# Row sums through a 65th weight column, and the last eight chunks by halves of the batch, in an fp32 row-normalised product

## Chip, cores and metric

One core of a Trainium2 chip (trn2). The metric is the device time of one execution in microseconds. The kernel before: median 142.11 us over 3 runs (142.04 to 142.53).

## What is computed

`r_inputs` X is 1024 x 12500 (the batch by the buckets), `embeddings` E is 12500 x 64, all fp32:

```
out = jnp.matmul(inputs, embeddings)
s = jnp.sum(inputs, axis=-1, keepdims=True)
out = jnp.where(s > 0, out / s, jnp.zeros_like(out))
```

The result is 1024 x 64. The inputs are 54.4 MB and each is used once.

## The kernel before

The host transposes X and puts E beside it: a row of `packed` is one bucket, with 1024 values of the batch and 64 of the embedding. 128 buckets, one on each partition, are a **chunk**; there are 98 (97 of 128 rows, the last of 96 with padding). Transfers are by tiles: 22 of four chunks, then 3 of two and 4 of one (SIZES, line 9). They go to a ring of 9 slots. The SyncE queue (SP) issues all of them in order (line 121); from the tenth on it first waits until TensorE and VectorE are done with the slot (lines 118, 119).

**Product.** For each chunk TensorE multiplies twice (`multiply`, line 134): the weights are the 64 columns of E, the moving operand is one half of the batch, 512 columns. Half 0 goes to PSUM partitions 0 to 63 of `acc`, half 1 to partitions 64 to 127 of the same bank. All 98 chunks accumulate there.

**Row sums.** In each body tile VectorE adds three of the four chunks into `wide_sum` (line 182); from tile 17 on it adds chunk by chunk into `tail_sum` (line 193). The fourth chunk of a tile goes through TensorE with a weight block of 32 columns of ones (`sum_rows`, line 143), in four groups of 32 output partitions. `wide_sum` follows in the same way after tile 18, `tail_sum` ahead of the last chunk (line 161), the last chunk itself at the end (line 164).

**End.** ScalarE copies the product in two parts (line 226), TensorE turns them (line 170), VectorE turns the sums (line 200), takes the reciprocals (line 203), scales (line 213) and copies where the sum is positive (line 218). The two output transfers go out from the SP queue and from the ScalarE queue (lines 125, 228).

Of the kernel before, what the change touches and what calls it, by code (L numbers as in the profile page):

```python
# [4 lines left out]
P = 128  # L5
CHUNK_TILE = 4
BODY = 22
WIDE = 17
SIZES = [CHUNK_TILE] * BODY + [2] * 3 + [1] * 4
LAST_ROWS = 96  # L10
SLOTS = 9
ROWS_PADDED = P * (sum(SIZES) - 1) + LAST_ROWS


def rec_kernel(nc: bass.Bass, packed: bass.AP, out: bass.AP):
    fp32 = mybir.dt.float32
    u32 = mybir.dt.uint32
    ALU = mybir.AluOpType
    AX = mybir.AxisListType
# [3 lines left out]
    DIM, HALF = 64, 512  # L23
    BATCH = 2 * HALF
    WIDTH = BATCH + DIM
    QUAD = 32
    GROUPS = P // QUAD
    BLOCKS = BATCH // P
    C = CHUNK_TILE
    ADDED = C - 1  # L30
    TILES = len(SIZES)
    LAST = TILES - 1
    FLUSH_AFTER = WIDE + 1

    ctx = ExitStack()
    with ctx:  # L36
# [9 lines left out]
        ring = [sb(f"ring{i}", [P, C, WIDTH]) for i in range(SLOTS)]  # L46
        wide_sum = sb("wide_sum", [P, ADDED, BATCH])
        tail_sum = sb("tail_sum", [P, BATCH])
        ones = sb("ones", [P, QUAD])
        ident = sb("ident", [P, P])  # L50
        turned = sb("turned", [P, BLOCKS * QUAD])
        inverse = sb("inverse", [P, BLOCKS])
        positive = sb("positive", [P, BLOCKS], u32)
        acc_sb = sb("acc_sb", [P, HALF])
        scaled = sb("scaled", [P, BLOCKS, DIM])
        result = sb("result", [P, BLOCKS, DIM])

        acc = ps("acc", [P, HALF])
        sum_ps = ps("sum_ps", [P, 512])[:, 0:BLOCKS * QUAD]
        flip = [ps(f"flip{f}", [P, 512])[:, 0:HALF // 2] for f in range(2)]  # L60

        landed = [sem(f"landed{i}") for i in range(SLOTS)]
        multiplied = sem("multiplied")
        wide_added = sem("wide_added")
        tail_added = sem("tail_added")
# [4 lines left out]
        product_ready = sem("product_ready")  # L70
        sums_ready = sem("sums_ready")
        acc_copied = sem("acc_copied")
        flipped = sem("flipped")
        sums_turned = sem("sums_turned")
# [7 lines left out]
        def slot(n):  # L82
            return ring[n % SLOTS]

        def wait_landed(eng, n):
            eng.wait_ge(landed[n % SLOTS], 16 * (n // SLOTS + 1))  # L86

        def rows_of(n):
            return LAST_ROWS if n == LAST else P

        def summed_by_pe(n):
            if n < BODY:
                return C - 1
            return 1 if n in (BODY + 1, BODY + 2) else None

        def added(n):
            return [c for c in range(SIZES[n]) if c != summed_by_pe(n)] if n != LAST else []


        def wide_count(n):
            return n

        def tail_count(n):
            return sum(len(added(m)) for m in range(WIDE, n + 1)) - 1

        def wait_added(eng, n):
            if n < WIDE:
                eng.wait_ge(wide_added, wide_count(max(n, 1)))  # L110
            else:
                eng.wait_ge(tail_added, tail_count(n))

        @block.sync
        def _(sp):
            for n in range(TILES):
# [3 lines left out]
                at, k, size = P * sum(SIZES[:n]), rows_of(n), SIZES[n]  # L120
                sp.dma_start(slot(n)[0:k, 0:size, :],  # L121
                             packed[at:at + k * size, :].rearrange("(p c) w -> p c w", c=size)
                             ).then_inc(landed[n % SLOTS], 16)
            sp.wait_ge(result_ready, 1)
            sp.dma_start(out[:, 0:HALF // 2], result[:, 0:BLOCKS // 2, :].rearrange("p j d -> p (j d)")
                         ).then_inc(stored, 16)
            sp.wait_ge(stored, 32)

        @block.tensor
        def _(pe):  # L130
            def multiply(n, c):
                k = rows_of(n)
# [6 lines left out]
            def sum_rows(x, first=False, last=False):  # L139
                k = x.shape[0]  # L140
                by_group = x.rearrange("p (h u g i) -> p g u h i", h=2, g=GROUPS, i=QUAD)
                for g in range(GROUPS):
                    mm = nc.tensor.matmul(sum_ps[QUAD * g:QUAD * (g + 1), :], ones[0:k], by_group[:, g],  # L143
                                          start=first, stop=last)
                return mm

            pe.wait_ge(ones_ready, 1)
            for n in range(LAST):
                wait_landed(pe, n)
                for c in range(SIZES[n]):  # L150
                    mm = multiply(n, c)
                c = summed_by_pe(n)
                if c is not None:
                    mm = sum_rows(slot(n)[:, c, 0:BATCH], first=n == 0)
                mm.then_inc(multiplied, 1)
                if n == FLUSH_AFTER:
                    pe.wait_ge(wide_added, wide_count(WIDE - 1))
                    for c in range(ADDED):
                        sum_rows(wide_sum[:, c, :])
            pe.wait_ge(tail_added, tail_count(LAST - 1))  # L160
            sum_rows(tail_sum[:])
            wait_landed(pe, LAST)
            multiply(LAST, 0).then_inc(product_ready, 1)
            sum_rows(slot(LAST)[0:LAST_ROWS, 0, 0:BATCH], last=True).then_inc(sums_ready, 1)
            pe.wait_ge(ident_ready, 1)
            for f in range(2):
                pe.wait_ge(acc_copied, f + 1)
                for u in range(2):
                    at = P * (2 * f + u)
                    mm = nc.tensor.transpose(flip[f][:, P * u:P * (u + 1)], acc_sb[:, at:at + P], ident[:])  # L170
                mm.then_inc(flipped, 1)

        @block.vector
        def _(dve):
            for n in range(1, WIDE):
                if n == 1:
                    wait_landed(dve, 0)
                else:
                    dve.wait_ge(wide_added, wide_count(n - 1))
                wait_landed(dve, n)  # L180
                before = slot(0)[:, 0:ADDED, 0:BATCH] if n == 1 else wide_sum[:]
                nc.vector.tensor_tensor(wide_sum[:], before, slot(n)[:, 0:ADDED, 0:BATCH],  # L182
                                        ALU.add).then_inc(wide_added, 1)
            done = 0
            for n in range(WIDE, LAST):
                wait_landed(dve, n)
                for c in added(n):
                    if n == WIDE and c == 0:
                        continue
                    if done:  # L190
                        dve.wait_ge(tail_added, done)
                    before = tail_sum[:] if done else slot(WIDE)[:, 0, 0:BATCH]
                    nc.vector.tensor_tensor(tail_sum[:], before, slot(n)[:, c, 0:BATCH],  # L193
                                            ALU.add).then_inc(tail_added, 1)
                    done += 1

            dve.wait_ge(sums_ready, 1)
            nc.vector.transpose(turned[:], sum_ps).then_inc(sums_turned, 1)  # L200
            dve.wait_ge(sums_turned, 1)
            sums = turned[:].rearrange("p (j q) -> p j q", q=QUAD)[:, :, 0]
            nc.vector.reciprocal(inverse[:], sums).then_inc(scale_ready, 1)  # L203
            nc.vector.tensor_scalar(positive[:], sums, 0.0, None, ALU.is_gt).then_inc(scale_ready, 1)  # L204

            def over_block(t, b):
                return t[:, b].unsqueeze(2).broadcast_to((P, BLOCKS // 2, DIM))

            dve.wait_ge(scale_ready, 2)
            parts = [slice(0, BLOCKS // 2), slice(BLOCKS // 2, BLOCKS)]  # L210
            for f, b in enumerate(parts):
                dve.wait_ge(flipped, f + 1)
                nc.vector.tensor_tensor(scaled[:, b, :], flip[f].rearrange("p (j d) -> p j d", d=DIM),  # L213
                                        over_block(inverse, b), ALU.mult).then_inc(scaled_ready, 1)
# [46 lines left out]
```

## Time and profile before

| | |
|---|---|
| median of 3 runs | 142.11 us |
| the profiled execution | 141.97 us, its span 140.2 us |
| granted TensorE clock, mean | 0.993 |
| TensorE busy (matmuls) | 109.0 us, 628 instructions |
| TensorE weight loads | 31.9 us, 628 |
| VectorE busy | 81.6 us, 44 |
| DMA | 54.81 MB, mean 391 GB/s over the span |

An instruction's line is that of kernel.py. Busy time of an engine is the time in which at least one of its instructions runs; matmuls overlap one another, so the mean length of one, times their number, is more than the busy time. "Idle before" is the time in which the engine stood still ahead of the instructions named, with what released them. The granted clock is that of TensorE, 1.00 for 2.4 GHz.

### The profile page before, as it was taken

Reading aid. Unit: us, or ns where it says so; the run is one execution under the profiler, and the core shown is the slowest. Engines: PE = TensorE matmul, PEld = TensorE weight load, DVE = VectorE, ACT = ScalarE, POOL = GpSimd, SP = SyncE. Lnnn points to the kernel's source line nnn. Section 1 sums busy time; section 2 is a strip of 40 time slices with the busy share of each in tenths; the row PEclk is TensorE's granted clock in tenths of the full one; section 3 lists DMA queues with packets and bytes.
Section 4 is the critical chain, followed back from the end, with each engine's and each line's share of the span. In section 5 each row is a group of like instructions: output and inputs, shape, how many; then the busy total and the mean of one; then the engine's idle time right before and its main releaser. Section 6 shows DMA issues by size and latency. Waiting matters only on the chain.

```text
span 140.2 us, 1419 instructions
## 1 busy us (share of the span) xinstructions
PE 109.0 (78%) x628; PEld 31.9 (23%) x628; DVE 81.6 (58%) x44; ACT 1.9 (1%) x3; POOL 1.2 (1%) x8
## 2 busy tenths in 40 slices
PE   0019999979779878878878977977979977999880
PEld 0003222312212312312321321321323321232120
DVE  0000747746746846846845945945655955998633
ACT  3000000000000000000000000000000000000010
POOL 3000000000000000000000000000000000000000
PEclk9999999999999999999999999999999999999997
DMA  5999999999999999999999999999999999999302
GB/s 149 407 447 417 432 437 427 442 412 442 417 432 432 422 437 422 417 442 422 427 432 422 442 422 417 437 417 447 417 417 447 412 442 395 420 417 381 93 0 75
DMA packets 4438, 54.81 MB, mean 391 GB/s; under 512 B 496, under 2 KB 752, under 8 KB 1232
## 3 DMA queue, kind: packets, MB, share of 16 engines
q1 hardware_dynamic: 4288, 54.59, 92.7%
q10 hardware_dynamic: 144, 0.13, 0.3%
q8 instruction: 5, 0.08, 0.2%
q14 instruction: 1, 0.01, 0.0%
HBM read 54.45 MB, written 0.26 MB: 390 GB/s over the span
## 4 chain that ended last, share of the span: by engine, by line
DMA 85%; PE 8%; DVE 4%; issue 1%; SPq 0%; DVEq 0%
DMA ring<-in_packed_dram 85%; PE acc L134 6%; DVE wide_sum L182 2%; PE sum_ps L143 2%; DVE tail_sum L193 1%; PE flip L170 0%; DVE scaled L213 0%; DVE result L218 0%; SPq L121 0%; DVEq L36 0%; DVE positive L204 0%; DVEq L86 0%; SPq L110 0%
## 5 line engine op out<-in xcount | busy, mean ns | idle before, releaser
L134 PE MATMUL acc<-ring 128*64 128x512 f32 x392 | 92.7, 614 | 27.1 <-DMA ring<-in_packed_dram 27.1
L182 DVE TENSOR_TENSOR wide_sum<-wide_sum,ring 128x3072 f32<-128x3072 f32 x15 | 50.4, 3358 | 27.6 <-DMA ring<-in_packed_dram 27.6
L134 PEld LDWEIGHTS acc<-ring 128*64 128x64 f32 x392 | 26.6, 140 | 81.9 <-issue 54.0
L193 DVE TENSOR_TENSOR tail_sum<-tail_sum,ring 128x1024 f32<-128x1024 f32 x20 | 24.5, 1225 | 9.6 <-DMA ring<-in_packed_dram 8.9
L143 PE MATMUL sum_ps<-ring,ones 128*32 128x256 f32 (+1 forms) x200 | 16.0, 391 | 0.0
L182 DVE TENSOR_TENSOR wide_sum<-ring 128x3072 f32<-128x3072 f32 x1 | 3.4, 3358 | 15.0 <-DMA ring<-in_packed_dram 15.0
L143 PEld LDWEIGHTS sum_ps<-ring,ones 128*32 128x32 f32 (+1 forms) x200 | 3.9, 108 | 20.3 <-issue 20.3
L226 ACT COPY acc_sb<-acc 128x256 f32<-128x256 f32 x2 | 0.6, 376 | 133.2 <-PE acc L134 133.2
L193 DVE TENSOR_TENSOR tail_sum<-ring 128x1024 f32<-128x1024 f32 x1 | 1.2, 1226 | 1.8 <-DMA ring<-in_packed_dram 1.8
L200 DVE STREAM_TRANSPOSE turned<-sum_ps 128x256 f32<-128x256 f32 x1 | 0.5, 451 | 2.3 <-PE sum_ps L143 2.3
L143 PE MATMUL sum_ps<-wide_sum,ones 128*32 128x256 f32 x24 | 1.5, 379 | 0.0
L226 ACT ACT_TABLE_LOAD x1 | 1.3, 1283 | 0.7 <-PEq L253 0.7
L143 PEld LDWEIGHTS sum_ps<-wide_sum,ones 128*32 128x32 f32 x24 | 0.8, 110 | 0.5
L143 PE MATMUL sum_ps<-tail_sum,ones 128*32 128x256 f32 x8 | 0.6, 391 | 0.2 <-DVE tail_sum L193 0.2
L213 DVE TENSOR_TENSOR scaled<-flip,inverse 128x256 f32<-128x256 f32 x2 | 0.8, 420 | 0.0
L218 DVE COPY_PREDICATED result<-positive,scaled 128x256 f32<-128x256 uint32 x2 | 0.8, 436 | 0.0
L170 PE MATMUL flip<-ident,acc_sb 128*128 128x128 f32 x4 | 0.6, 280 | 0.0
L235 POOL MEMSET result<- 128x512 f32 x1 | 0.5, 528 | 0.0
L170 PEld LDWEIGHTS flip<-ident,acc_sb 128*128 128x128 f32 x4 | 0.4, 142 | 0.5 <-issue 0.4
L143 PEld LDWEIGHTS sum_ps<-tail_sum,ones 128*32 128x32 f32 x8 | 0.2, 108 | 1.1 <-DVE tail_sum L193 1.1
L237 POOL TENSOR_SCALAR_AFFINE_SELECT ident<-ident 128x128 f32<-128x128 f32 x1 | 0.3, 293 | 0.0
L203 DVE RECIPROCAL inverse<-turned 128x8 f32<-128x8 f32 x1 | 0.2, 203 | 0.0
(7 smaller groups left out, 0.8 us busy)
## 6 DMA issues: line engine op xcount, KB each, us to landing
ring<-in_packed_dram SPq DMA_DIRECT2D x22, 2176.0 KB, 42.1
ring<-in_packed_dram SPq DMA_DIRECT2D x3, 1088.0 KB, 37.3
ring<-in_packed_dram SPq DMA_DIRECT2D x3, 544.0 KB, 27.3
ring<-in_packed_dram SPq DMA_DIRECT2D x1, 408.0 KB, 19.8
out_dram<-result SPq DMA_DIRECT2D x1, 128.0 KB, 1.8
out_dram<-result ACTq DMA_DIRECT2D x1, 128.0 KB, 1.8
```

The lines of the kernel that those rows point to most:

```text
L134: mm = nc.tensor.matmul(acc[DIM * h:DIM * (h + 1), :], slot(n)[0:k, c, BATCH:WIDTH], slot(n)[0:k, c, HALF * h:HALF * (h + 1)], start=n == ...
L143: mm = nc.tensor.matmul(sum_ps[QUAD * g:QUAD * (g + 1), :], ones[0:k], by_group[:, g], start=first, stop=last)
L170: mm = nc.tensor.transpose(flip[f][:, P * u:P * (u + 1)], acc_sb[:, at:at + P], ident[:])
L182: nc.vector.tensor_tensor(wide_sum[:], before, slot(n)[:, 0:ADDED, 0:BATCH], ALU.add).then_inc(wide_added, 1)
L193: nc.vector.tensor_tensor(tail_sum[:], before, slot(n)[:, c, 0:BATCH], ALU.add).then_inc(tail_added, 1)
L200: nc.vector.transpose(turned[:], sum_ps).then_inc(sums_turned, 1)
L203: nc.vector.reciprocal(inverse[:], sums).then_inc(scale_ready, 1)
L213: nc.vector.tensor_tensor(scaled[:, b, :], flip[f].rearrange("p (j d) -> p j d", d=DIM), over_block(inverse, b), ALU.mult).then_inc(scaled ...
L218: nc.vector.copy_predicated(result[:, b, :], over_block(positive, b), scaled[:, b, :]).then_inc(result_ready, 1)
L226: nc.scalar.copy(acc_sb[:, half], acc[:, half]).then_inc(acc_copied, 1)
L235: nc.gpsimd.memset(result[:], 0.0).then_inc(result_zeroed, 1)
L237: nc.gpsimd.affine_select(out=ident[:], in_=ident[:], compare_op=ALU.not_equal, fill=1.0, base=0, pattern=[[-1, P]], channel_multiplier=1) ...
```

## The change

The weights of a chunk are now 65 columns, the 64 of E and one of ones, so that the row sums come out as the 65th row of the product. The strips of ones are set once by POOL, in all buffers; the transfers leave them alone, and the weights are read with a stride of 4 (or of the number of chunks in the buffer). The sums on VectorE and the matmuls with 32 columns of ones are gone. Each half of the batch has a PSUM bank of its own, on partitions 0 to 64: `left_acc` and `early_acc`.

The order: first a chunk of 84 rows alone, then 21 tiles of four chunks through a ring of 6 slots, then tiles of 2, 2 and 1 in buffers of their own. The last eight chunks are loaded and multiplied for the left half of the batch first (four transfers of two chunks), then for the right half (transfers of 2, 2, 2, 1, 1 chunks). When the whole chunks are done, the right half's product so far (`early_acc`) is copied by ScalarE and carried through an identity matmul into two new banks of 256 columns each, `third_acc` and `fourth_acc`, where the right half of the last eight chunks is added. The left half is copied, turned, scaled and stored while the right half is still being multiplied. ScalarE copies the third quarter and VectorE the fourth. Both output transfers are issued by SP.

```
+BODY = 21
+SLOTS = 6
+EDGE_HEAD = [1]
+EDGE_TAIL = [2, 2, 1]
+GROUP = 8
+FIRST_ROWS = BUCKETS % P
+PIECES_LEFT = [2, 2, 2, 2]
+PIECES_RIGHT = [2, 2, 2, 1, 1]
...
+    M = DIM + 1
...
+            for n in range(BODY):
                 if n >= SLOTS:
                     sp.wait_ge(multiplied, n - SLOTS + 1)
-                    wait_added(sp, n - SLOTS)
...
+                sp.dma_start(ring[n % SLOTS][:, 0:body[n][3]], source(body[n])).then_inc(landed[n % SLOTS], 16)
+            for i in range(HEAD, len(edges)):
+                load_edge(i)
+            for i in range(len(left)):
+                sp.dma_start(left_x[:, left_at(i):left_at(i) + left[i][3]], source(left[i])
+                             ).then_inc(left_landed[i], 16)
+            for i in range(len(right)):
+                sp.dma_start(right_x[:, right_at(i):right_at(i) + right[i][3]], source(right[i])
+                             ).then_inc(right_landed[i], 16)
...
-                for h in range(2):
-                    mm = nc.tensor.matmul(acc[DIM * h:DIM * (h + 1), :], slot(n)[0:k, c, BATCH:WIDTH],
-                                          slot(n)[0:k, c, HALF * h:HALF * (h + 1)],
-                                          start=n == 0 and c == 0, stop=n == LAST)
...
+            def weights(buf, rows, chunks, at, c):
+                return buf[0:rows, at:at + M * chunks].rearrange("p (m c) -> p m c", c=chunks)[:, :, c]
+
+            def multiply_whole(buf, rows, chunks, first=False, last=False):
+                for c in range(chunks):
+                    w = weights(buf, rows, chunks, chunks * BATCH, c)
+                    nc.tensor.matmul(left_acc, w, buf[0:rows, c * BATCH:c * BATCH + HALF], start=first, stop=False)
+                    mm = nc.tensor.matmul(early_acc, w, buf[0:rows, c * BATCH + HALF:(c + 1) * BATCH],
+                                          start=first, stop=last and c == chunks - 1)
                 return mm
...
+            for i in range(len(left)):
+                pe.wait_ge(left_landed[i], 16)
+                for k in range(PIECES_LEFT[i]):
+                    c = left_at(i) // HALF + k
+                    mm = nc.tensor.matmul(left_acc, weights(left_x, P, GROUP, GROUP * HALF, c),
+                                          left_x[:, c * HALF:(c + 1) * HALF], start=False,
+                                          stop=i == len(left) - 1 and k == PIECES_LEFT[i] - 1)
+                if i == 0:
+                    pe.wait_ge(ident_ready, 1)
+                    pe.wait_ge(early_copied, 1)
+                    nc.tensor.matmul(third_acc, ident[:], early_sb[:, 0:QUARTER], start=True, stop=False)
+                    nc.tensor.matmul(fourth_acc, ident[:], early_sb[:, QUARTER:HALF], start=True, stop=False)
+            mm.then_inc(left_ready, 1)
+            for i in range(len(right)):
+                pe.wait_ge(right_landed[i], 16)
+                for k in range(PIECES_RIGHT[i]):
...
+                    third = nc.tensor.matmul(third_acc, w, right_x[:, c * HALF:c * HALF + QUARTER],
+                                             start=False, stop=last)
+                    fourth = nc.tensor.matmul(fourth_acc, w, right_x[:, c * HALF + QUARTER:(c + 1) * HALF],
+                                              start=False, stop=last)
+                if i == 1:
+                    pe.wait_ge(left_copied, 1)
+                    to_batch_major(left_flip, 0, left_sb).then_inc(left_turned, 1)
+            third.then_inc(right_ready, 1)
+            fourth.then_inc(right_ready, 1)
+            pe.wait_ge(third_copied, 1)
+            to_batch_major(right_flip, 0, third_sb)
+            pe.wait_ge(fourth_copied, 1)
+            to_batch_major(right_flip, 2, fourth_sb).then_inc(right_turned, 1)
...
+            dve.wait_ge(result_zeroed, 1)
+            scale(left_flip, left_turned, 0)
+            dve.wait_ge(right_ready, 2)
+            nc.vector.tensor_copy(fourth_sb[:], fourth_acc).then_inc(fourth_copied, 1)
+            scale(right_flip, right_turned, 1)
...
+            for i, e in enumerate(edges):
+                nc.gpsimd.memset(edge[i][:, e[3]:e[3] + e[1]], 1.0)
+            nc.gpsimd.memset(left_x[:, GROUP * (HALF + DIM):GROUP * (HALF + M)], 1.0)
+            for i in range(SLOTS):
+                mm = nc.gpsimd.memset(ring[i][:, C * (BATCH + DIM):C * (BATCH + M)], 1.0)
+            mm.then_inc(ones_ready, 1)
```

## Rows read from the trace of the kernel before

**Rows 1.** The page: busy time by engine; DMA share in 40 slices, tenths.

```profile
PE 109.0 (78%) x628; PEld 31.9 (23%) x628; DVE 81.6 (58%) x44; ACT 1.9 (1%) x3; POOL 1.2 (1%) x8
...
DMA  5999999999999999999999999999999999999302
```

**Rows 2.** Stretch 15 to 120 us: busy by engine, granted clock, DMA share, GB/s.

```profile
15.00:120.00 105.00, 88.41 (x524) 26.03 (x522) 68.30 (x28) 0.00 (x0) 0.00 (x0) 1.00 1.00 427
```

**Rows 3.** The chain that ended last, shares of the span by engine.

```profile
DMA 85%; PE 8%; DVE 4%; issue 1%; SPq 0%; DVEq 0%
```

**Rows 4.** Timeline, one tile: start us, us, engine, line, operation, count, idle.

```profile
61.79 3.65 PE L134 MATMUL acc<-ring 128*64 128x512 f32 x16 [0.97 <-DMA ring<-in_packed_dram]
65.38 0.64 PE L143 MATMUL sum_ps<-ring,ones 128*32 128x256 f32 x8
66.99 3.65 PE L134 MATMUL acc<-ring 128*64 128x512 f32 x16 [0.97 <-DMA ring<-in_packed_dram]
```

**Rows 5.** Timeline of all engines, the end.

```profile
134.05 1.08 PE L134 MATMUL acc<-ring 96*64 96x512 f32 x4
...
135.18 0.65 ACT L226 COPY acc_sb<-acc 128x256 f32<-128x256 f32 x2 [133.16 <-PE acc L134]
...
138.00 0.37 ACTq L228 DMA_DIRECT2D out_dram<-result  x1
```

**Rows 6.** Timeline cut at 61.795, 62.005, 62.277; loads; groups: busy, mean ns.

```profile
61.79 0.64 PE L134 MATMUL acc<-ring 128*64 128x512 f32 x1 [0.97 <-DMA ring<-in_packed_dram]
...
61.79 0.65 PE L134 MATMUL acc<-ring 128*64 128x512 f32 x2 [0.97 <-DMA ring<-in_packed_dram]
...
61.79 1.07 PE L134 MATMUL acc<-ring 128*64 128x512 f32 x3 [0.97 <-DMA ring<-in_packed_dram]
...
62.27 0.14 PEld L134 LDWEIGHTS acc<-ring 128*64 128x64 f32 x2 [0.29 <-issue]
...
L134 PE MATMUL acc<-ring 128*64 128x512 f32 x388 | 91.7, 614 | 27.1 <-DMA ring<-in_packed_dram 27.1
...
L218 DVE COPY_PREDICATED result<-positive,scaled 128x256 f32<-128x256 uint32 x2 | 0.8, 436 | 0.0
L213 DVE TENSOR_TENSOR scaled<-flip,inverse 128x256 f32<-128x256 f32 x2 | 0.8, 420 | 0.0
L226 ACT COPY acc_sb<-acc 128x256 f32<-128x256 f32 x2 | 0.6, 376 | 133.2 <-PE acc L134 133.2
```

**Rows 7.** The transposes: timeline cut at 135.84, and whole; weight loads.

```profile
135.69 0.41 PE L170 MATMUL flip<-ident,acc_sb 128*128 128x128 f32 x2
...
135.69 0.63 PE L170 MATMUL flip<-ident,acc_sb 128*128 128x128 f32 x4
...
L170 PEld LDWEIGHTS flip<-ident,acc_sb x4: 140/141/144, 135.7 to 135.9; 128*128 128x128 f32 x4
```

**Rows 8.** VectorE's sums, groups by line: count, busy us, mean ns.

```profile
L182 DVE TENSOR_TENSOR wide_sum<-wide_sum,ring 128x3072 f32<-128x3072 f32 x15 | 50.4, 3358 | 27.6 <-DMA ring<-in_packed_dram 27.6
...
L193 DVE TENSOR_TENSOR tail_sum<-tail_sum,ring 128x1024 f32<-128x1024 f32 x20 | 24.5, 1225 | 9.6 <-DMA ring<-in_packed_dram 8.9
```

**Rows 9.** The first tile (timeline), and the stretch 9.87 to 14.95.

```profile
9.90 6.33 PE L134 MATMUL acc<-ring 128*64 128x512 f32 x16 [9.90 <-DMA ring<-in_packed_dram]
10.78 0.26 PEld L134 LDWEIGHTS acc<-ring 128*64 128x64 f32 x2 [0.58 <-issue]
...
15.04 0.26 PEld L134 LDWEIGHTS acc<-ring 128*64 128x64 f32 x2 [0.59 <-issue]
...
9.87:14.95 5.08, 5.05 (x12) 1.64 (x14) 0.00 (x0) 0.00 (x0) 0.00 (x0) 1.00 0.98 422
```

**Rows 10.** Timeline: row sums, then the next tile's first load.

```profile
122.52 0.64 PE L143 MATMUL sum_ps<-ring,ones 128*32 128x256 f32 x8
123.09 0.20 PEld L134 LDWEIGHTS acc<-ring 128*64 128x64 f32 x4 [0.41 <-issue]
```

**Rows 11.** The stretch 132 to 133 us, the last data.

```profile
132.00:133.00 1.00, 0.78 (x4) 0.20 (x4) 0.80 (x1) 0.00 (x0) 0.00 (x0) 1.00 0.05 22
```

More of the change, by code:

```diff
@@ L5, with layout, add @@
 P = 128
+BUCKETS = 12500
+BATCH = 1024
+DIM = 64
+HALF = BATCH // 2
 CHUNK_TILE = 4
[L7 to L12, printed above, removed]
+BODY = 21
[6 more added lines that the diff above has]
+PIECES_RIGHT = [2, 2, 2, 1, 1]
+def layout():
+    parts, at = [], 0
+    def add(name, chunks, rows, width):
+        nonlocal at
+        parts.append((name, chunks, rows, width, at))
+        at += rows * width
+    for c in EDGE_HEAD:
+        add("edge", c, FIRST_ROWS, c * (BATCH + DIM))
+    for _ in range(BODY):
+        add("body", CHUNK_TILE, P, CHUNK_TILE * (BATCH + DIM))
+    for c in EDGE_TAIL:
+        add("edge", c, P, c * (BATCH + DIM))
+    for i, c in enumerate(PIECES_LEFT):
+        add("left", c, P, c * HALF + (GROUP * DIM if i == 0 else 0))
+    for c in PIECES_RIGHT:
+        add("right", c, P, c * HALF)
+    return parts, at
 def rec_kernel(nc: bass.Bass, packed: bass.AP, out: bass.AP):
@@ L18, in rec_kernel @@
     ALU = mybir.AluOpType
[L19 to L28, printed above, removed]
-    C = CHUNK_TILE
[L30 to L33, printed above, removed]
+    M = DIM + 1
+    C = CHUNK_TILE
+    QUARTER = HALF // 2
+    parts, _ = layout()
+    edges = [p for p in parts if p[0] == "edge"]
+    body = [p for p in parts if p[0] == "body"]
+    left = [p for p in parts if p[0] == "left"]
+    right = [p for p in parts if p[0] == "right"]
+    HEAD = len(EDGE_HEAD)
     ctx = ExitStack()
@@ L102, in wide_count, with source, left_at @@
[L102 to L112, printed above, removed]
+        def source(p):
+            _, _, rows, width, at = p
+            return packed[at:at + rows * width].rearrange("(p w) -> p w", w=width)
+        def left_at(i):
+            return sum(PIECES_LEFT[i + 1:]) * HALF
@@ L114, in _, with right_at, load_edge @@
+        def right_at(i):
+            return sum(PIECES_RIGHT[:i]) * HALF
         @block.sync
         def _(sp):
-            for n in range(TILES):
+            def load_edge(i):
+                _, _, rows, width, _ = edges[i]
+                sp.dma_start(edge[i][0:rows, 0:width], source(edges[i])).then_inc(edge_landed[i], 16)
+            for i in range(HEAD):
+                load_edge(i)
+            for n in range(BODY):
                 if n >= SLOTS:
                     sp.wait_ge(multiplied, n - SLOTS + 1)
-                    wait_added(sp, n - SLOTS)
[L120 to L123, printed above, removed]
@@ L127, in _ @@
+            for i in range(len(right)):
+                sp.dma_start(right_x[:, right_at(i):right_at(i) + right[i][3]], source(right[i])
+                             ).then_inc(right_landed[i], 16)
+            for half in range(2):
+                sp.wait_ge(result_ready, half + 1)
+                sp.dma_start(out[:, 4 * half * DIM:4 * (half + 1) * DIM],
+                             result[:, 4 * half:4 * half + 4, :].rearrange("p j d -> p (j d)")).then_inc(stored, 16)
             sp.wait_ge(stored, 32)
@@ L145, in sum_rows, with to_batch_major @@
+            def to_batch_major(flip, first_block, product_sb):
+                for u in range(product_sb.shape[1] // P):
+                    at = M * (first_block + u)
+                    mm = nc.tensor.transpose(flip[:, at:at + M], product_sb[:, P * u:P * (u + 1)], ident[:])
                 return mm
             pe.wait_ge(ones_ready, 1)
[L148 to L171, printed above, removed]
+            for i in range(HEAD):
+                pe.wait_ge(edge_landed[i], 16)
+                multiply_whole(edge[i], edges[i][2], edges[i][1], first=i == 0)
@@ L184, in _ @@
[L184 to L195, printed above, removed]
@@ L199, in _ @@
[L199 to L207, printed above, removed]
@@ L221, in _ @@
         @block.scalar
         def _(act):
-            act.wait_ge(product_ready, 1)
-            for f in range(2):
-                half = slice(HALF // 2 * f, HALF // 2 * (f + 1))
-                nc.scalar.copy(acc_sb[:, half], acc[:, half]).then_inc(acc_copied, 1)
-            act.wait_ge(result_ready, 2)
-            act.dma_start(out[:, HALF // 2:HALF], result[:, BLOCKS // 2:BLOCKS, :].rearrange("p j d -> p (j d)")
-                          ).then_inc(stored, 16)
+            act.wait_ge(early_ready, 1)
```

165 lines of the change are left out of this document (93 added, 72 removed).

## The prediction

> **What bounds the kernel now.** The page comes first. TensorE is busy for 78% of the span, VectorE for 58%, the DMA engines for nine tenths or more of nearly every slice, at 427 GB/s over the 105 us in the middle [rows 1, 2]. The chain that ended last is 85% transfers into the ring [rows 3]. So TensorE's busy share is high and still not what ends the kernel. One tile of four chunks in mid-kernel says how much room there is: its 16 matmul instructions take 3.65 us, the 8 of the row sums 0.64 us (0.57 to the next start), then TensorE is idle 0.97 us until the next tile lands, 5.20 us after the last [rows 4]. TensorE needs some 4.2 of every 5.20 us; transfers set the pace with a margin of a fifth. VectorE's 3.36 us sum per tile lies beside this. The tail is short, but none of it is hidden: last product matmul ends 135.13, end of span 140.2 [rows 5].
>
> **What one matmul instruction costs** is the number on which everything hangs, and the mean of 614 ns [rows 6] does not give it, because the instructions overlap. A tile has 4 chunks x 2 halves = 8 matmuls in the program and 16 in the trace, so each fp32 matmul is two instructions. Cut at three points, the timeline shows how they run [rows 6]: the first ends at 61.79 + 0.64; with the second, the end is 61.79 + 0.65; the third is in by 62.277, with two weight loads from 62.27. So the instructions run two at a time, almost together, one for the batch half that goes to PSUM partitions 0 to 63 and one for 64 to 127, and a pair takes 0.43 us. A chunk is two pairs, 0.86 us. Each instruction is thus 512 columns in 0.43 us, and it gets a neighbour for nothing because its weights are 64 columns wide and the other one's output lies in the other half of the partitions.
>
> Is 0.43 us what one costs when it has no neighbour? The final transposes are the only matmuls here that fill all output partitions, one at a time: two of 128 columns cover 0.41 us, four 0.63 us, so each step is 0.11 us [rows 7]. Four times 0.11 is 0.44 us for 512 columns. That is the same price without a neighbour.
>
> **The change, part by part.**
>
> *Ones in the weights.* The weights of a chunk become 65 columns. The output takes partitions 0 to 64 for either batch half, so the two halves no longer lie in separate halves of the array. I take it that they then run one after the other. A chunk is 2 halves x 2 instructions x 0.43 = 1.72 us in place of 0.86. What it removes from TensorE (row sums: 8 instructions, 0.57 us per tile) does not make that up: a tile goes from 4.2 to 16 x 0.43 = 6.87 us, while its data take 5.20 us. TensorE becomes the bound. VectorE's sums go, 75 us in their two large groups [rows 8], and gain nothing: they lay beside the path, but for the last of them, 1.2 us behind the last data but one; TensorE now sets the end in any case.
>
> *The head.* The first transfer is the 84-row chunk (0.37 MB); TensorE does it while the first full tile is still coming. The first tile lands at 9.87 us now [rows 9]; 0.37 MB at 427 GB/s more is 0.86 us, so body work starts at 10.7 us. SP issues one DMA more ahead of the tile, and POOL sets eleven small strips of ones; both are done while the first transfers run.
>
> *The clock at the start.* In the first tile the first matmul starts at 9.90 and the weight loads come in twos, six of these from 10.78 to 15.04: 0.85 us apart, twice the later 0.43 [rows 9], although the window row gives a granted clock of 1.00. That spacing is what the lower level (1.2 of 2.4 GHz) gives. The six steps from 9.90 to 15.04 lose 0.425 each, 2.6 us in all, after an idle TensorE. Now these are hidden in the wait for data; in the new kernel they are on the path. Bounds: 0 (the short burst on the 84-row chunk already raises the clock) to 3.0 (a seventh step). I take 2.6, what the rows have.
>
> *Body, tail chunks, left half.* 21 tiles x 6.87 = 144.3; five chunks x 1.72 = 8.6; left half of eight chunks, 8 x 0.86 = 6.9. Slots fall from 9 to 6, and SP waits on TensorE alone: each tile is asked for five tiles (34 us) ahead; when transfers outrun TensorE this costs nothing. From the issue of the last tile on, at the end of tile 14 (about 116 us), SP waits for nothing: 9.4 MB are left, 22 us at 427 GB/s, so all data lie in SBUF by about 141 us. The order left first, then right, was meant for data that land last; here no piece is waited for.
>
> *Right half.* 8 chunks x 2 quarters x 2 instructions of 256 columns: half of 0.43, 0.215 us each, so 6.9 us. Upper bound from the row sums: 8 such instructions, four at a time, take 0.57 us, or 0.285 per step at most [rows 10]; 32 x 0.07 = 2.2 us more.
>
> *Early product through identity.* Four instructions of 256 columns, 0.9 us. ScalarE's copy of 512 columns, 0.65 us as the two of 256 together [rows 5], is hidden behind the first left piece (1.72 us). Without that cover it would cost about 0.7.
>
> *Left transposes.* At most 4 x 0.11 = 0.4 us. The copy, the scaling and the first output lie beside the right half.
>
> *After the last matmul.* Now: 135.13 to 140.2, that is 5.1 us with the sums of the last chunk (0.57) between. Then, from a last end T: copies of third and fourth quarter on ScalarE and VectorE at once, T + 0.05 to T + 0.47 (a copy of 256 is a mean 0.38 us [rows 6]; for VectorE out of PSUM I take the 0.42 of its scaling [rows 6]); transposes to T + 0.9; reciprocal to scaling 0.28, so T + 1.2; scaling 0.42 and predicated copy 0.43, T + 2.1; output issue and landing as now, 138.00 to 140.2, 2.2 us: T + 4.3. A gain of 0.8.
>
> **Sum.** 10.7 + 2.6 + 144.3 + 8.6 + 6.9 + 0.9 + 6.9 + 0.4 = 181.3 us; the drain of the last instruction (0.59 long against 0.43 apart) 0.16; tail 4.3: span 185.7 against 140.2. The profiled execution took 141.97 us, 1.8 more than its span; with that, 187.5 us. It was 0.14 us under the median of 142.11, less than I can resolve. No weight load is counted: a load of 140 ns runs under the matmul before it [rows 6].
>
> **Rivals.**
>
> *A: one instruction alone is cheaper than a pair (faster).* The pair would share something (reading or writing), and each alone would take 0.215 us for 512 columns. Then a tile takes 3.4 us, transfers stay the bound, and the changed tail counts. The point from which this decides is 5.20 / 16 = 0.325 us per instruction; below it the kernel is bound by transfers. Data end at about 132.9 us as now (22 GB/s in the last window [rows 11]), one chunk of right half 0.5, tail 4.3: span 137.7, time 139.5 us. For it: the trace holds no 512-column matmul without a neighbour. Against it: the transposes, which pay 0.11 us per 128 columns alone, and the row sums, which run four at a time and pay at most 0.285 us for 256 columns, no more per column than the pairs but for the changes of shape between them: four abreast are no dearer than two. In a sentence of its own: the Trainium skill, page "TensorE: Matmul & The Clock Gate", section Back-to-back issue gap, says that in a long stream matmuls of 512 columns come every 131 ns rather than the 216 of an isolated one; scaled to the two-pass instruction here that is an estimate of 0.26 us, on rival A's side of the point. By that rule the trace disagrees: streams here keep 0.43 us over a whole tile. Chance 5%.
>
> *B: weight loads come out into the open.* There are 412 instructions with a load each; a load in full would add 0.14 us, 58 us in all: 245 us. The weights are read with a stride of 4 or 8 elements, which no row shows, and a load that takes over 0.43 us would not fit under a matmul. Against it: the transposes, whose loads of 140 ns for 128 full-width columns run at 0.11 us per step [rows 7]. The Trainium skill, same page, Part 3, The mechanism, says that a weight load overlaps matmuls in flight only when its row group differs; here every load and every matmul uses all 128 rows, and the rows show them overlapped. Chance 4%. A small part of it (10 to 20 ns an instruction) would be 4 to 8 us, and is in the range.
>
> *C: the halves still overlap.* If 65 columns did not keep the two halves apart, the tile would take 3.4 us and the result would be A's; I hold it with A.
>
> **How the numbers follow.** Forecast, TensorE bound at 0.43 us per instruction: 89%. A: 5%. B: 4%. Between them, some other limit near the old time: 2%. Low end: no clock loss (2.6) and data 1 us sooner, 183.9, so 183.5. High end: right half 2.2, and up to 18 ns on each instruction, 7.4: 197. The measurement can tell about 0.5% from no change. Faster by more than that 0.05, within it 0.01, slower 0.94.
>
> **What would show it.** Right: matmuls of 512 columns 0.43 us apart singly; TensorE busy over 90% of the span and the head of the chain; about 6.87 us per tile; transfers at some 325 GB/s after the ring has filled and finished near 141 us, 40 us ahead of the end; SP waiting on TensorE. Wrong: any idle time of TensorE on data in the body, a spacing under 0.33 us (A), gaps filled by weight loads (B), or a tail with waits for left or right pieces.

## The result, and the profile after

The changed kernel takes 185.30 us (median of 4 runs, 184.94 to 185.88) against 142.07 us: 1.306 times the time before, 95% interval 1.298 to 1.314. The forecast was 187.5 us, in a range of 183.5 to 197. The profiled execution took 185.88 us with a span of 184.1.

The page, the rows that answer to [rows 1, 3]. In the second row PE and in the rows DMA and GB/s each digit or number is one fortieth of the span; the last row is the chain that ended last:

```profile
span 184.1 us, 937 instructions
...
PE 174.9 (95%) x420; PEld 79.8 (43%) x420; DVE 2.6 (1%) x9; ACT 2.8 (2%) x4; POOL 1.4 (1%) x18
...
PE   0799999999999999999999999999999999999992
...
DMA  6999999999999999999789889799993000000000
GB/s 208 431 427 439 431 435 431 424 424 420 424 424 443 439 427 435 401 337 424 253 295 401 299 284 409 250 422 420 415 409 150 0 4 0 0 0 0 0 28 28
...
PE 93%; DMA 4%; DVE 1%; SPq 0%; issue 0%
```

TensorE and transfers have changed places. TensorE executes 420 matmul instructions instead of 628 and yet is busy for 174.9 us instead of 109.0; the chain that ended last is 93% TensorE, where it was 85% transfers. The DMA engines are full for half of the span, then uneven, then silent for the last quarter: all data lie in SBUF 40 us before the end. VectorE has gone from 81.6 to 2.6 us, which bought nothing.

The timeline of TensorE in mid-kernel, cut at 61.2, answers to [rows 4, 6]; the first row is the left half of a chunk, the second the start of its right half:

```profile
60.07 1.02 PE L163 MATMUL left_acc<-ring 128*65 128x512 f32 x2
60.93 0.59 PE L164 MATMUL early_acc<-ring 128*65 128x512 f32 x1
```

Two instructions of one half begin at 60.07 and last together 1.02 us (0.43 apart, the second 0.59 long); only then, at 60.93, does the other half begin. Before, the other half began with the first [rows 6]. A chunk takes 1.72 us instead of 0.86.

Windows of the changed kernel, columns as in [rows 2]:

```profile
20.00:80.00 60.00, 60.00 (x141) 27.25 (x140) 0.00 (x0) 0.00 (x0) 0.00 (x0) 1.00 1.00 427
85.00:124.00 39.00, 39.00 (x92) 17.69 (x91) 0.00 (x0) 0.00 (x0) 0.00 (x0) 1.00 0.88 334
140.00:175.00 35.00, 35.00 (x91) 16.06 (x90) 0.00 (x0) 1.16 (x2) 0.00 (x0) 1.00 0.01 2
```

The first is deceptive if read alone: transfers at 427 GB/s and full DMA engines, exactly as when they were the bound. They are only running ahead into the six slots. Once these are full, at about 85 us, the rate falls to 334 GB/s, which is what TensorE eats: 2.23 MB per 6.87 us is 324. TensorE is busy for the whole of all three windows; that, not the DMA share, tells the bound here. The list of waits says the same from the queue's side: SP waited 106.2 us for TensorE, 15 times, before it could issue a tile.

```profile
SPq L140 <- PE early_acc L164: 106.2, 15, 14.9
```

The start and the end, from the timeline (answering to [rows 5, 9]):

```profile
4.28 1.94 PE L163 MATMUL left_acc<-edge 84*65 84x512 f32 x2 [4.28 <-DMA edge<-in_packed_dram]
...
9.34 1.98 PE L163 MATMUL left_acc<-ring 128*65 128x512 f32 x2 [1.42 <-DMA ring<-in_packed_dram]
...
14.53 1.07 PE L164 MATMUL early_acc<-ring 128*65 128x512 f32 x2
...
15.01 0.20 PEld L163 LDWEIGHTS left_acc<-ring 128*65 128x65 f32 x1 [0.26 <-issue]
15.44 1.02 PE L163 MATMUL left_acc<-ring 128*65 128x512 f32 x2
```

```profile
164.79 1.88 PE L192 MATMUL left_acc<-left_x 128*65 128x512 f32 x4
...
172.52 0.59 PE L207 MATMUL third_acc<-right_x,left_x 128*65 128x256 f32 x2
...
172.96 0.59 PE L209 MATMUL fourth_acc<-right_x,left_x 128*65 128x256 f32 x2
...
179.30 0.59 PE L209 MATMUL fourth_acc<-right_x,left_x 128*65 128x256 f32 x2
```

The first tile starts at 9.34. Its first instructions are half pace (two of them last 1.98 us, later 1.02) until 15.01, where the weight loads begin to come 0.43 us apart: eight starts, seven steps, from 9.34. The left half of the last eight chunks starts at 164.79, the right half at 172.52, the last matmul ends at 179.30 + 0.59 = 179.89, and 4.2 us follow.

### The profile page after: what moved, and what is told of

It is laid out like the page before. It is cut to its first block, busy times and chain, and to the rows that moved or that the text cites. A ratio compares the mean times of both kernels' runs of the same rounds, so it can differ in the third digit from the quotient of the medians.

```text
span 184.1 us, 937 instructions
## 1 busy us (share of the span) xinstructions
PE 174.9 (95%) x420; PEld 79.8 (43%) x420; DVE 2.6 (1%) x9; ACT 2.8 (2%) x4; POOL 1.4 (1%) x18
## 4 chain that ended last, share of the span: by engine, by line
PE 93%; DMA 4%; DVE 1%; SPq 0%; issue 0%
PE left_acc L163 43%; PE early_acc L164 42%; DMA ring<-in_packed_dram 4%; PE left_acc L192 4%; PE third_acc L207 2%; PE fourth_acc L209 2%; SPq L133 0%; DVE result L236 0%; DVE scaled L232 0%; PE third_acc L198 0%; DVE fourth_sb L243 0%; PE fourth_acc L199 0%; PE right_flip L171 0%; PE left_flip L171 0%; DVE inverse L229 0%
## 5 line engine op out<-in xcount | busy, mean ns | idle before, releaser
L163 PE MATMUL left_acc<-ring 128*65 128x512 f32 x168 | 87.6, 604 | 1.4 <-DMA ring<-in_packed_dram 1.4
L164 PE MATMUL early_acc<-ring 128*65 128x512 f32 x168 | 86.7, 598 | 0.0
L163 PEld LDWEIGHTS left_acc<-ring 128*65 128x65 f32 x168 | 32.7, 195 | 42.8 <-issue 39.7
L164 PEld LDWEIGHTS early_acc<-ring 128*65 128x65 f32 x168 | 32.8, 195 | 40.9 <-issue 40.9
L163 PE MATMUL left_acc<-edge 128*65 128x512 f32 (+1 forms) x12 | 7.0, 672 | 4.3 <-DMA edge<-in_packed_dram 4.3
L192 PE MATMUL left_acc<-left_x 128*65 128x512 f32 x16 | 7.2, 592 | 0.0
L164 PE MATMUL early_acc<-edge 128*65 128x512 f32 (+1 forms) x12 | 7.0, 670 | 0.0
L207 PE MATMUL third_acc<-right_x,left_x 128*65 128x256 f32 x16 | 4.8, 383 | 0.0
L209 PE MATMUL fourth_acc<-right_x,left_x 128*65 128x256 f32 x16 | 4.8, 379 | 0.0
L192 PEld LDWEIGHTS left_acc<-left_x 128*65 128x65 f32 x16 | 3.2, 197 | 3.4 <-issue 3.3
```

Source lines behind the costliest of these rows:

```text
L163: nc.tensor.matmul(left_acc, w, buf[0:rows, c * BATCH:c * BATCH + HALF], start=first, stop=False)
L164: mm = nc.tensor.matmul(early_acc, w, buf[0:rows, c * BATCH + HALF:(c + 1) * BATCH], start=first, stop=last and c == chunks - 1)
L192: mm = nc.tensor.matmul(left_acc, weights(left_x, P, GROUP, GROUP * HALF, c), left_x[:, c * HALF:(c + 1) * HALF], start=False, stop=i == l ...
L207: third = nc.tensor.matmul(third_acc, w, right_x[:, c * HALF:c * HALF + QUARTER], start=False, stop=last)
L209: fourth = nc.tensor.matmul(fourth_acc, w, right_x[:, c * HALF + QUARTER:(c + 1) * HALF], start=False, stop=last)
```

## Experiments

In the edits a line with - is the changed kernel (or the kernel named), one with + the experiment. Ratios are to the kernel before, measured on the same chip in the same rounds.

### Is it the 65th column, or where the output lies?

**w64_serial**: 64 weight columns, no ones and no wait for them. Row sums are left out: the division takes a product column in their place, so the result is not the one wanted.

```
-    M = DIM + 1
+    M = DIM
...
-                sums, products = by_block[:, :, DIM], by_block[:, :, 0:DIM]
+                sums, products = by_block[:, :, 0], by_block[:, :, 0:DIM]
```

> The changed kernel with 64 weight columns in place of 65: the ones column and its row sums are left out (the division takes a product column in their place), all else as it is, both halves of the batch still on PSUM partitions 0 to 63. Theory 1 (two matmuls run together only when they write different halves of the partitions): instructions stay 0.43 us apart one by one, 6.87 us per tile, time within 0.5 us of the changed kernel, about 185 us. Rival (the 65th column itself, by making the weights wider than half the array or by its loads, is what costs): pairs come back, transfers set the pace, 137 to 145 us.

Measured 186.44 us, ratio 1.315 (1.313 to 1.318). Taking the wide weights away brings no pair back: in its timeline, as above, the next half starts 0.86 us after the one before.

```profile
59.20 1.02 PE L163 MATMUL early_acc<-ring 128*64 128x512 f32 x2
60.06 1.02 PE L162 MATMUL left_acc<-ring 128*64 128x512 f32 x2
```

So it is not the width of the weights as such. It came out 1.1 us above the changed kernel's first measurement, more than the 0.5 expected; beside a repeat of the changed kernel, further down, the two are 0.2 us apart.

**w64_paired**: w64_serial, and the right half moves to the other partitions, with its copy and its identity; the row sums are left out here too.

```
-        early_acc = ps("early_acc", [P, 512])[0:M, :]
+        early_acc = ps("early_acc", [P, 512])[M:2 * M, :]
...
-        early_sb = sb("early_sb", [M, HALF])
+        early_sb = sb("early_sb", [P, HALF])[M:2 * M, :]
```

> The kernel of w64_serial with one thing more: the right half's product accumulates on PSUM partitions 64 to 127 instead of 0 to 63 (and its copy and identity stay there); the row sums are left out here too. The last eight chunks stay unpaired. Theory 1: the body runs in pairs, 3.5 us of TensorE per tile, and is bound by transfers at 5.2 us per tile; the last eight chunks in halves cost TensorE 0.86 us per half chunk where their data take 0.61, so it ends TensorE-bound, at 123.5 (first left piece) + 6.9 + 0.9 + 6.9 + 0.4 = 138.7, tail 4.3, span 143, time 145 us. Rival (separate banks, strided weights or the order of the instructions prevent overlap): no pairs, 185 us.

Measured 145.18 us, ratio 1.025 (1.023 to 1.026); the sum said 145. The timeline in mid-kernel:

```profile
63.55 0.59 PE L162 MATMUL left_acc<-ring 128*64 128x512 f32 x1
63.55 0.19 PEld L162 LDWEIGHTS left_acc<-ring 128*64 128x64 f32 x1 [0.23 <-issue]
63.55 0.59 PE L163 MATMUL early_acc<-ring 128*64 128x512 f32 x1
63.55 0.19 PEld L163 LDWEIGHTS early_acc<-ring 128*64 128x64 f32 x1
63.97 0.59 PE L162 MATMUL left_acc<-ring 128*64 128x512 f32 x1
```

Both halves begin at 63.55, the next pair at 63.97. One slice of partitions, with weights, strides, banks and order the same, is worth 41 us. The edit says only where a product is written; what that sets inside TensorE no run shows. The tail of this kernel shows the same fact from the other side: the last eight chunks, unpaired, run behind their data (0.86 us of TensorE for 0.61 us of transfer), which is why this kernel, with no row sums at all, is still slower than the one before.

**before_unpaired**: the same in the kernel before, which has unstrided weights and keeps its row sums. ScalarE copies four pieces at the end in place of two.

```
-        acc = ps("acc", [P, HALF])
+        acc = [ps(f"acc{h}", [P, HALF])[0:DIM] for h in range(2)]
...
-                    mm = nc.tensor.matmul(acc[DIM * h:DIM * (h + 1), :], slot(n)[0:k, c, BATCH:WIDTH],
+                    mm = nc.tensor.matmul(acc[h], slot(n)[0:k, c, BATCH:WIDTH],
```

> The kernel before with its two product matmuls of a chunk on the same PSUM partitions, 0 to 63 of two banks (ScalarE puts the second half on partitions 64 to 127 when it copies). Weights stay 64 columns, unstrided; row sums stay. Theory 1 (only the place of the output decides whether two run together): 16 x 0.43 + 0.57 + 0.1 = 7.5 us per tile; 9.9 + clock 2.6 + 22 x 7.5 + 10 chunks x 1.72 + other sums 4 + tail 5: span 204, time 203 to 207 us. Rival (something in the changed kernel other than the partitions, as its strided weights, took the pairs away there): 142 us, pairs at 0.43.

Measured 206.86 us, ratio 1.456 (1.451 to 1.461). A tile takes 7.58 us, in which the sixteen product instructions come one by one:

```profile
72.81 7.08 PE L134 MATMUL acc<-ring 128*64 128x512 f32 x16
79.82 0.64 PE L143 MATMUL sum_ps<-ring,ones 128*32 128x256 f32 x8
80.39 7.08 PE L134 MATMUL acc<-ring 128*64 128x512 f32 x16
```

This is [rows 4] with 7.08 in place of 3.65. It also prices what the change does get right: with no pairs in either, the changed kernel is 21 us faster (206.9 to 185.7), and the row sums on TensorE, 7.58 - 6.87 = 0.7 us in each of 22 tiles, are about 15 of these. What makes up the other 6 stays open.

### The start

**warm_start**: matmuls on constant data, read by nobody, so that TensorE is busy from 1.1 us.

```
+            def warm(count):
+                for _ in range(count):
+                    nc.tensor.matmul(warm_acc, warm_x[:, 0:P], warm_x[:], start=True, stop=True)
+
+            pe.wait_ge(warm_ready, 1)
+            warm(3)
...
+            warm(4)
```

> The changed kernel with matmuls on constant data that nobody reads ahead of the first chunk (3) and between it and the first tile (4), 128 weights by 256 columns each, so that TensorE is busy from about 1.3 us on. Theory (the first tile runs at half pace because TensorE stood idle before it; six steps of 0.854 and one of 0.476 us cost 2.7 us): the first tile's instructions come 0.43 us apart from the start, and the time falls by 2.0 to 2.7 us, to about 182.8. Rival (the slow stretch belongs to the first 15 us of an execution, or to first use of the banks, whatever ran before): steps of 0.85 us until about 15 us as before, time unchanged or up to 1 us longer.

Measured 183.65 us, ratio 1.299 (1.294 to 1.303), against 185.30 and, repeated, 185.74 for the changed kernel: 1.7 to 2.1 us less, at the low edge of what was expected. Those two were measured on other chips. On the same chip and in the same rounds stand w64_serial (186.44) and whole_tail (186.26), which a repeat further down cannot tell from the changed kernel; against them it is 2.6 to 2.8 us. Of the six runs four lie between 183.44 and 183.69, two at 184.6 and 185.7, so there is a gain, and its size is uncertain by a microsecond. TensorE's timeline:

```profile
1.09 2.93 PE L179 MATMUL warm_acc<-warm_x 128*128 128x256 f32 x6 [1.09 <-POOL warm_x L267]
4.67 1.04 PE L166 MATMUL left_acc<-edge 84*65 84x512 f32 x2 [0.65 <-DMA edge<-in_packed_dram]
...
6.41 1.89 PE L179 MATMUL warm_acc<-warm_x 128*128 128x256 f32 x8
9.61 1.13 PE L166 MATMUL left_acc<-ring 128*65 128x512 f32 x2 [1.31 <-DMA ring<-in_packed_dram]
```

The head chunk's two instructions last 1.04 us instead of 1.94, the first tile's 1.13 instead of 1.98. The profiled span is 181.8 against 184.1, 2.3 us less, although this execution's first tile landed 0.27 us later; together 2.6, the term in the sum. So the slow stretch goes with what TensorE did before it, not with the age of the execution.

How long it lasts differs between executions of kernels that start alike. In w64_serial_again:

```profile
9.81 1.98 PE L162 MATMUL left_acc<-ring 128*64 128x512 f32 x2 [1.59 <-DMA ring<-in_packed_dram]
11.59 1.64 PE L163 MATMUL early_acc<-ring 128*64 128x512 f32 x2
13.07 1.02 PE L162 MATMUL left_acc<-ring 128*64 128x512 f32 x2
```

Four instructions take 3.26 us there, 1.72 at full pace: 1.5 us lost, where the profiled execution of the changed kernel lost 2.7. Read in the same way, whole_tail lost 1.8 us and, repeated, 2.3, w64_serial 2.4, the changed kernel repeated 2.6. Why it varies stays open; differences of about 1 us between profiled executions can come from it alone.

### What the order of the halves is worth

**whole_tail**: the last eight chunks as four tiles of two whole chunks; both halves copied, turned and scaled at the end.

```
-EDGE_TAIL = [2, 2, 1]
-PIECES_LEFT = [2, 2, 2, 2]
-PIECES_RIGHT = [2, 2, 2, 1, 1]
+EDGE_TAIL = [2, 2, 1, 2, 2, 2, 2]
+PIECES_LEFT = []
+PIECES_RIGHT = []
```

> The changed kernel with the order undone: the last eight chunks are whole chunks in four tiles of two, both halves of the product are copied (512 columns on ScalarE and on VectorE), turned and scaled after the last matmul. Theory (all data lie in SBUF 40 us before the end, so the order hides no transfer; it only hides the left half's end work, 1.5 us, and pays for it with the identity matmuls 0.86 and the left transposes 0.45 on TensorE): last matmul ends 1.3 us sooner, tail 5.5 instead of 4.2 us, time within 0.7 us of the changed kernel. Rival (the order is worth what its tail saves, some 2 to 3 us): 187.5 us or more.

Measured 186.26 us, ratio 1.314 (1.312 to 1.316): 1.0 us over the changed kernel, between the two expectations, and measured on another chip. Hence a second measurement, with the changed kernel among them.

> The changed kernel once more, as it is, on the same chip and in the same rounds as the next three, because whole_tail and w64_serial came out 1.0 and 1.1 us above it on another chip while their profiled spans (183.9, 184.7) lie close to its own (184.1). Expected 185 to 186.5 us.

> whole_tail again beside after_again. Theory (the order of the halves gives back in the tail what it costs TensorE): within 0.7 us of after_again. Rival (the order is worth about 1 us): 0.8 to 1.3 us above it.

> w64_serial again beside after_again; row sums left out. Theory (the 65th column costs nothing in itself): within 0.5 us of after_again. Rival (64 columns are slower by 1 us for some reason of their own): 0.8 us or more above it.

Side by side: the changed kernel 185.74 us, ratio 1.308 (1.304 to 1.312); whole_tail 185.52, 1.308 (1.305 to 1.312); w64_serial 185.96, 1.311 (1.309 to 1.314). Neither the order of the halves nor the 65th column as such can be told from nothing. The profile of whole_tail's first measurement, at the end:

```profile
177.22 1.02 PE L155 MATMUL early_acc<-edge 128*65 128x512 f32 x2
...
178.28 0.69 DVE L205 COPY early_sb<-early_acc 65x512 f32<-65x512 f32 x1 [178.28 <-PE early_acc L155]
...
181.33 0.45 DVE L200 COPY_PREDICATED result<-positive,scaled 128x256 f32<-128x256 uint32 x1
```

Its last matmul ends at 178.24, 5.7 us before the end of its span of 183.9; the changed kernel's ends at 179.89, 4.2 us before 184.1. The order shortens what follows the last matmul by 1.5 us. It pays with 1.2 us of matmuls: 0.86 from the first identity matmul at 166.51 to the next product at 167.37, and 0.3 for the left transposes, not the 0.45 expected. That leaves 0.3 us, below what these runs resolve. (The last matmuls lie 1.65 us apart; the other 0.45 is the start, where whole_tail's first tile came 0.40 us later and the slow stretch cost 0.85 us less.) It was made to hide the last transfers, and here there are none left to hide.

### With the pairs kept

**both**: the order of the changed kernel, pairs everywhere, the row sums as before. In the last eight chunks even chunks of a half went to partitions 0 to 63 and odd ones to 64 to 127, and the matmul that turns the product adds them.

```
+                for k in range(2):
+                    mm = nc.tensor.matmul(bank[M * k:M * (k + 1)], half_weights(c + k), x[:, HALF * k:HALF * (k + 1)],
+                                          start=first[k], stop=last)
...
+                    mm = nc.tensor.matmul(flip[half][:, M * u:M * (u + 1)], product_sb[:, P * u:P * (u + 1)], fold[:],
+                                          start=True, stop=True)
```

> A kernel that keeps the pairs and the order of the changed kernel. Left half of the batch on PSUM partitions 0 to 63, right half on 64 to 127; in the last eight chunks even and odd chunks of one half go to the two sides and are added by the matmul that turns the product (two identities, one under the other), so that these run in pairs too. Row sums as in the kernel before: VectorE adds, matmuls with 32 columns of ones for the rest, one sum bank for each half. Theory (transfers are the bound again, and only what follows the last data counts): last data at 132.9 us, product of the last chunk 0.5, its sums, the transpose, reciprocal and scaling until 1.9 after the data, copy, issue and landing 2.7: span 137.5, time 139.3 us, 138.8 to 140.5, that is 1 to 2% under the kernel before. Rival 1 (VectorE falls behind in the last 10 us, since its sums of halves take as long as their data): 141 to 143. Rival 2 (the pairs of the tail do not form because they load different weights): TensorE-bound tail, 143 or more.

Measured 142.16 us, ratio 1.0025 (1.001 to 1.004): a miss, by rival 1's time though not by its mechanism. Windows and timeline of its last 10 us:

```profile
130.00:131.00 1.00, 1.00 (x6) 0.20 (x2) 0.90 (x2) 0.03 (x1) 0.00 (x0) 1.00 0.44 168
131.00:132.00 1.00, 1.00 (x10) 0.96 (x8) 0.70 (x2) 0.00 (x0) 0.00 (x0) 1.00 0.19 74
132.00:133.00 1.00, 1.00 (x20) 0.71 (x21) 0.14 (x1) 0.00 (x0) 0.00 (x0) 1.00 0.00 0
```

```profile
134.08 1.15 PE L207 MATMUL right_bank<-right_x,left_x 128*64 128x256 f32 x8
...
135.95 1.10 PE L213 MATMUL flip<-fold,right_sb 128*128 128x64 f32 x8
```

Data end by 132, VectorE has gaps, and TensorE is busy throughout: it starts the last two chunks at 134.08, two microseconds after they are there. It was TensorE that fell behind. Its last wait for data ends at 109.46; at 113.56 it works off `wide_sum` in 1.49 us, and from there it never stands idle. The turning, eight instructions of 0.14 us per half, each with its own load of 128 columns, adds 1.10 us twice. How much of the delay each brings was not separated.

**quarters**: three things differ from `both`. In body and tail a half runs as a pair of quarters, 256 columns each, so that two transposes turn it; `wide_sum` is worked off over three tiles; the left half is turned and summed after the first right piece. In the edit a line with - is `both`.

```
+            def multiply_half(bank, w, x, first=False, last=False):
+                for t in range(2):
+                    mm = nc.tensor.matmul(bank[M * t:M * (t + 1)], w, x[:, QUARTER * t:QUARTER * (t + 1)],
+                                          start=first, stop=last)
+                return mm
...
-    WIDE = 18
+    WIDE = 15
```

> The kernel called both ended bound by TensorE: from 112 us on it never stood idle, data were all in by 132 us, and its last product matmuls began at 134.08. Three causes are mended. The quarters of a half run as a pair (256 columns each, one on PSUM partitions 0 to 63, one on 64 to 127), in the body and in the last eight chunks, so that ScalarE copies 256 columns and two transposes of 128 x 128 (0.25 us) do what eight loads of folded weights did in 1.10 us; the flush of wide_sum is spread over three tiles; the left half is turned and summed after the first right piece. Theory: last product matmul ends at 132.6 to 133.2, the sums 0.9 later, scaling 1.6 after it, end of span 4.8 after it, 137.4 to 138.2, time 139.2 to 140.0 us, 1.2 to 2% under the kernel before. Rival 1 (256-column pairs cost more than 0.215 us, as twice the weight loads must go in: over 0.32 makes the body TensorE-bound): 143 us or more. Rival 2 (TensorE still falls behind in the last 10 us): 141 to 142.

Measured 141.02 us against 141.96, ratio 0.9933 (0.9908 to 0.9958): 0.4 to 0.9% under the kernel before, and the fastest here, but a miss too: 1.0 us over the upper end of its theory and at the low edge of its rival 2 (TensorE still falls behind). The three changes were made at once, so none has a price of its own. The timeline, and a window from it:

```profile
60.48 0.60 PE L175 MATMUL left_bank<-ring 128*64 128x256 f32 x4
60.91 0.60 PE L175 MATMUL right_bank<-ring 128*64 128x256 f32 x4
...
131.98 2.87 PE L175 MATMUL right_bank<-right_x,left_x 128*64 128x256 f32 x24
...
134.78 0.64 PE L190 MATMUL sums<-right_x,ones 128*32 128x128 f32 x16
```

```profile
133.00:133.50 0.50, 0.50 (x8) 0.47 (x6) 0.47 (x1) 0.00 (x0) 0.00 (x0) 1.00 0.17 45
```

Pairs of 256 columns cost 0.43 us per half chunk, so rival 1 is out. The last product matmul ends at 134.85, 1.7 us after the latest that the theory had; what follows takes 4.5 us against 4.8 (span 139.4). Both causes have a part in the 1.7. Bytes still move from 133.0 to 133.5 (45 GB/s) and none after, while in `both` none moved from 132 to 133: the data came later. TensorE waits for nothing after 129.96 and ends its product about 1.4 us after the last bytes, where the last half chunk alone takes 0.43 and its drain 0.16: it was behind as well.

## Why the prediction was right

*The price of a lone instruction.* This carried the forecast, and it was argued from the transposes because no row showed it. The changed kernel has 0.43 us per instruction of 512 columns, one at a time, through the whole body; rival A (0.215 alone) is refuted. w64_serial, w64_paired and before_unpaired show what decides: two matmuls run together when they write different halves of the partitions, and 64 columns of weights are only the condition for being able to do so, as two outputs of 65 do not fit into 128 partitions side by side. The estimate of 0.26 us per instruction, worked out from the figure of the Trainium skill for long streams ("TensorE: Matmul & The Clock Gate", Back-to-back issue gap, 131 ns for 512 columns), is not what the trace shows: a stream of over 150 us keeps 0.43.

*The sum, term by term.* First tile at 10.7, measured 9.34; clock 2.6, measured 5.67 us for seven steps that cost 3.01 at full pace, 2.66; 89 whole chunks 152.9, measured 152.8 (164.79 - 9.34 - 2.66); left half with identity 7.8, measured 7.73; right half with the left transposes 7.3, measured 7.2 (172.52 to 179.89 less the drain of 0.16); tail 4.3, measured 4.2. Of the span's 1.6 us (185.7 against 184.1) 1.4 are in the first term. The forecast of 187.5 us lies 2.2 over the median of 185.30: 1.6 of the span, and 0.6 because the profiled execution was the slowest of the four. That the clock term fits to 0.1 us is in part luck: in the executions above it was 1.5 to 2.7 us.

*The mis-sized term* is "0.37 MB at 427 GB/s more is 0.86 us, so body work starts at 10.7 us". It took the queue to deliver its transfers one after the other. The windows up to the first tile's landing say otherwise:

```profile
0.00:9.34 9.34, 3.65 (x4) 0.76 (x4) 0.00 (x0) 1.28 (x1) 1.41 (x18) 1.00 0.83 322
```

That is 3.0 MB moved for the 2.6 needed. The kernel before had moved 328 GB/s x 9.87 us = 3.2 MB when its first tile of 2.23 MB was complete. A reading of this: the sixteen engines run ahead into the next transfer while the slowest finishes the first, and a chunk ahead of the tile uses capacity that was going elsewhere. It fits both rows and was not tested by itself. That the chunk ahead does not delay the first tile is seen more often: in the ten profiled executions with the 84-row chunk ahead the first tile starts at 9.30 to 9.81 us, in the two without it at 9.81 and 9.90.

*Right half and weight loads.* Instructions of 256 columns came every 0.216 us, at the lower bound. Strided loads are longer, 195 ns in the body (stride 4) and 198 in the last eight chunks (stride 8) against 140 before, and stay hidden under 0.43 and even under 0.216 us, so rival B is refuted:

```profile
L163 PE MATMUL left_acc<-ring 128*65 128x512 f32 x168 | 87.6, 604 | 1.4 <-DMA ring<-in_packed_dram 1.4
...
L163 PEld LDWEIGHTS left_acc<-ring 128*65 128x65 f32 x168 | 32.7, 195 | 42.8 <-issue 39.7
```

By the rule of the Trainium skill that was weighed there ("TensorE: Matmul & The Clock Gate", Part 3, The mechanism: overlap only when the row group differs) these loads would have been in the open. All loads of the body span all 128 rows and lie under matmuls over the same rows, so the trace disagrees with it.

*The order of the halves.* The prediction said that no piece would be waited for, and none is: the list of waits has no entry for `left_x` or `right_x`. That the data would be in by about 141 us, 40 before the end, held too (395 GB/s from 130 to 140 us, 4 from 140 to 150). The chance of 94% on slower rested on one inference from four transposes of 128 columns; it was the right inference, and a thin one.

## What to carry to other kernels

Count what runs abreast before adding a column. Where two fp32 products of 64 weight columns run side by side, the cost of the 65th column is not 1/64 but the neighbour, here 0.86 us per chunk; that the margin to the transfers was a fifth made it 43 us. Read the price of an instruction from the distance between starts, not from its mean length (614 ns before, 604 after, with the pace halved). And an order made to hide transfers is worth something only where transfers end last: look for the wait it removes before paying for it.

## What the runs showed of the hardware that was not expected

- Whether two product matmuls overlap depends on which half of the PSUM partitions each writes. Different banks on the same partitions do not help (w64_serial, 0.86 us per half), the same weights in different banks on different partitions do (w64_paired, starts within 0.01 us), with loads of 190 ns each under them.
- The granted clock of the windows reads 1.00 in the first 15 us, while instructions of 512 columns come 0.85 us apart; this stretch is seen in the spacing alone. A burst of 3.6 us on the head chunk did not end it: in six executions that start so the pace rose between 13.0 and 15.0 us. With matmuls from 1.1 us on, with gaps, it was over by 4.67 us.
- A pair of 256 columns costs half a pair of 512 (0.22 and 0.43 us), so splitting the product finer cost next to nothing here, where both parts have a neighbour (TensorE busy for 33.3 of 40 us in quarters, 32.7 in `both`).
